# Second node stage of a four-layer GNN: norm of z by fused vector operations with a row sum, variance of x2 from squares on ScalarE

## The chip, the cores and the metric

The kernel runs on one core of a Trainium2 chip. The metric is the time of one execution of the whole program in microseconds (us), as the device measures it; the kernel before has a median of 2761.21 us over three runs.

## The reference, cut to what matters

A graph with 10000 nodes of 512 features and 5000 edges goes through four layers of the form "x = x + layer(relu(layernorm(x)))". The change lies in the node half of the second layer, an attention layer. Its edge half has already left, in a table T1, the sum of messages for each run of edges that end in one node. What the node half computes is this:

```
h  = max(layernorm(x1), 0)                  # the layer's input
z  = out + h                                # out: the sum of messages that reach the node, or 0
z' = (z - mean(z)) / sqrt(var(z) + 1e-5) * gamma + beta
x2 = x1 + z'
rstd2, -mean2 * rstd2                       # of each row of x2, for the layernorm of the next layer
```

The table x2 in HBM holds per node the 512 features and four more columns: dis twice (a node's normalising factor, known from the first stage), dis * rstd2, and -mean2 * dis * rstd2. The third layer reads them.

## The kernel before, in words

The program is a chain of stages with a barrier between them: prepare, then edges and nodes of layer 0, messages, sums and nodes of layer 1 (`layer1_nodes`, lines 1761 to 1963, the stage of the change), edges and nodes of layer 2, and layer 3. `program` (from line 2695) calls them.

`layer1_nodes` takes the nodes in NG = 20 groups of 512 rows: 128 partitions by GROUP = 4 rows j. Nothing is planned by a tool; each engine has its program written out by hand, and semaphores tie them together. Every group g goes through these steps:

- **SyncE** loads the rows of x1 into one of four buffers X (line 1796, four groups ahead) and stores the finished rows from O (line 1802), both in one queue.
- **GpSimd** gathers four sets of rows from T1 into one of three buffers G (line 1819, four indirect DMAs, for the group three ahead, once TensorE is through with the buffer) and adds beta to X in one 128x2048 addition (line 1830). Its loop is: wait for the group's h, addition for g, gather for g + 3.
- **ScalarE** makes four small diagonal matrices D (`present`, line 1842), h = relu of the normed x1 (`norm1`, line 1849), takes the two square roots of each group (`root`, line 1854: of z and of x2), and norms z from PSUM into N (`norm2`, line 1862).
- **TensorE** sums D times G and h in PSUM (lines 1961, 1963), one bank for each row j, eight banks for two groups.
- **VectorE** takes mean and variance of z (`stats2`, lines 1890 and 1894), the factor and shift of the norm (`scale2`, lines 1899 and 1901), multiplies N by gamma (`weigh`, line 1906, 128x2048), adds X into O (`add`, line 1913, 128x2048), copies dis into O (line 1916), takes mean and variance of x2 (`stats3`, lines 1920 and 1924) and works out the last two columns (`scale3`, lines 1930, 1932 and 1935). In its loop over g the order is: stats2 of g + 1, scale3 of g - 1, weigh of g, scale2 of g + 1, add of g, stats3 of g.

Below, "the addition of g" is always GpSimd's line 1830 for group g.

Of the kernel before, what the change touches and what calls it, by code (L numbers as in the profile page):

```python
# [10 lines left out]
ALU = mybir.AluOpType  # L11
ACT = mybir.ActivationFunctionType

P = 128
# [1746 lines left out]
def layer1_nodes(nc, core, a, keep, x1, T1, x2, ahead):  # L1761
# [7 lines left out]
    z_step, z_var, z_std, z_norm, n_ready = (sem("nz_" + n) for n in ("step", "var", "std", "norm", "n"))  # L1769
    res_ready, times_gamma, summed = sem("n_res"), sem("n_gamma"), sem("n_sum")  # L1770
    o_step, o_var, o_std, out_ready = (sem("no_" + n) for n in ("step", "var", "std", "out"))
    stored = [sem("n_st0"), sem("n_st1")]

    with ExitStack() as st:
# [5 lines left out]
        N = sb("N", [P, 2, GROUP, F])  # L1780
        O = sb("O", [P, 2, GROUP, XW])
        two, three_ = core.stats(st, "nz"), core.stats(st, "no")
# [6 lines left out]
        def wide(v):  # L1789
            return over(v[:, :].unsqueeze(1), [P, GROUP, F])  # L1790

        with nc.Block() as block:
            @block.sync
            def _(sp):
                def load(g):
                    sp.dma_start(X[:, g % RX, :, :], group_rows(x1, g, XV)).then_inc(x_loaded[g % RX], 16)

                for b in range(RX):
                    sp.sem_inc(x_loaded[b], 16)
                for g in range(NG):  # L1800
                    sp.wait_ge(out_ready, g + 1)
                    sp.dma_start(group_rows(x2, g, XW), O[:, g % 2, :, :]).then_inc(stored[g % 2], 16)
                    if g + RX < NG:
                        load(g + RX)
                for b in range(2):
                    sp.wait_ge(stored[b], 16 * (NG // 2))

            @block.gpsimd
            def _(pool):
# [17 lines left out]
                for g in range(NG):  # L1827
                    pool.wait_ge(h_ready, GROUP * g + GROUP)
                    pool.sem_inc(go, 1)
                    pool.tensor_tensor(X[:, g % RX, :, 0:F], X[:, g % RX, :, 0:F], wide(beta), ALU.add).then_inc(res_ready, 1)  # L1830
                    if g + RG < NG:
                        gather(g + RG)

            @block.scalar
            def _(act):
# [9 lines left out]
                def norm1(g, rows):  # L1845
                    act.wait_ge(x_loaded[g % RX], 16 * (g // RX + 1))
                    for j in rows:
# [4 lines left out]
                def root(g, s, var, std):  # L1852
                    act.wait_ge(var, GROUP * g + GROUP)
                    act.activation(s["std"][:, both(g)], s["mv"][:, both(g), 1], ACT.Sqrt, bias=keep["eps"][:, 0:1]).then_inc(std, 1)

                def norm2(g):
                    act.wait_ge(z_norm, g + 1)
                    if g >= 2:
                        act.wait_ge(summed, g - 1)
                    for j in range(GROUP):  # L1860
                        i = GROUP * (g % 2) + j
                        act.activation(N[:, g % 2, j, :], z[:, i, :], ACT.Identity, bias=two["shift"][:, i:i + 1],
                                       scale=two["rstd"][:, i:i + 1]).then_inc(n_ready, 1)

                for g in range(2):
                    present(g)
                    norm1(g, range(GROUP))
                root(0, two, z_var, z_std)
                norm2(0)
                for g in range(NG):  # L1870
                    if g:
                        root(g - 1, three_, o_var, o_std)
                    if g + 2 < NG:
                        present(g + 2)
                        norm1(g + 2, (0, 1))
                    if g + 1 < NG:
                        root(g + 1, two, z_var, z_std)
                    if g + 2 < NG:
                        norm1(g + 2, (2, 3))
                    if g + 1 < NG:  # L1880
                        norm2(g + 1)
                root(NG - 1, three_, o_var, o_std)

            @block.vector
            def _(dve):
                def stats2(g):
# [4 lines left out]
                    dve.wait_ge(z_step, 5 * g + 4)  # L1891
# [4 lines left out]
                def scale2(g):  # L1896
                    n = both(g)
                    dve.wait_ge(z_std, g + 1)
                    dve.reciprocal(two["rstd"][:, n], two["std"][:, n]).then_inc(z_step, 1)
                    dve.wait_ge(z_step, 5 * g + 5)  # L1900
                    dve.scalar_tensor_tensor(out=two["shift"][:, n], in0=two["mv"][:, n, 0], scalar=-1.0, in1=two["rstd"][:, n],
                                             op0=ALU.mult, op1=ALU.mult).then_inc(z_norm, 1)

                def weigh(g):
                    dve.wait_ge(n_ready, GROUP * g + GROUP)
                    dve.tensor_tensor(N[:, g % 2, :, :], N[:, g % 2, :, :], wide(gamma), ALU.mult).then_inc(times_gamma, 1)

                def add(g):
# [3 lines left out]
                    dve.wait_ge(times_gamma, g + 1)  # L1912
                    dve.tensor_tensor(O[:, g % 2, :, 0:F], N[:, g % 2, :, :], X[:, g % RX, :, 0:F], ALU.add).then_inc(summed, 1)

                def stats3(g):
                    dve.tensor_copy(O[:, g % 2, :, F:F + 2], over(keep["dis"][:, GROUP * g:GROUP * g + GROUP].unsqueeze(2), [P, GROUP, 2])
                                    ).then_inc(o_step, 1)
                    dve.wait_ge(summed, g + 1)
                    for j in range(GROUP):
                        dve.bn_stats(three_["raw"][:, GROUP * (g % 2) + j, :], O[:, g % 2, j, 0:F]).then_inc(o_step, 1)  # L1920
                    dve.wait_ge(o_step, 7 * g + 5)
                    for j in range(GROUP):
                        i = GROUP * (g % 2) + j
                        dve.bn_aggr(three_["mv"][:, i, :], three_["raw"][:, i, :]).then_inc(o_var, 1)

                def scale3(g):

                    n = both(g)
                    dve.wait_ge(o_std, g + 1)
                    dve.reciprocal(three_["rstd"][:, n], three_["std"][:, n]).then_inc(o_step, 1)  # L1930
                    dve.wait_ge(o_step, 7 * g + 6)
                    dve.tensor_tensor(O[:, g % 2, :, F + 2:F + 3], three_["rstd"][:, n].unsqueeze(2),
                                      keep["dis"][:, GROUP * g:GROUP * g + GROUP].unsqueeze(2), ALU.mult).then_inc(o_step, 1)
                    dve.wait_ge(o_step, 7 * g + 7)
                    dve.scalar_tensor_tensor(out=O[:, g % 2, :, F + 3:XW], in0=three_["mv"][:, n, 0:1], scalar=-1.0,
                                             in1=O[:, g % 2, :, F + 2:F + 3], op0=ALU.mult, op1=ALU.mult).then_inc(out_ready, 1)

                stats2(0)
                scale2(0)
                for g in range(NG):  # L1940
                    if g + 1 < NG:
# [4 lines left out]
                    if g + 1 < NG:  # L1946
                        scale2(g + 1)
                    add(g)
                    stats3(g)
# [3 lines left out]
            def _(pe):  # L1953
                for g in range(NG):
                    pe.wait_ge(run_loaded[g % RG], 64 * (g // RG + 1))
                    pe.wait_ge(d_ready, GROUP * g + GROUP)
                    if g >= 2:
# [859 lines left out]
```

## Time and profile before

| what | value |
|---|---|
| median of three runs | 2761.21 us (2760.06 to 2762.33) |
| profiled execution, span from first to last instruction | 2758.8 us |
| around the span, against the median | 2.4 us |
| busy share of the span: PE, DVE, ACT, POOL | 86%, 57%, 39%, 30% |
| the stage of the change, first ScalarE to last VectorE instruction | 1902.46 to 2158.44 us |

The profiled execution's own time is its span; the three timed runs are listed apart from it. PE is TensorE, DVE VectorE, ACT ScalarE, POOL GpSimd, SP SyncE. The shares are means over stages with different limits, so they say nothing of one stage by themselves. In a timeline row the columns are start, duration, engine, line, operation, out<-in, shapes, count, and in brackets how long the engine had been idle and what ended that. In a row of a group of instructions (by line) durations stand as least/median/greatest in ns, then the first and the last start in us. A row with a count of 4 gives the length of the four together, start of the first to end of the last.

### The profile page before, as it was taken

How to read it: one execution, taken by the hardware profiler on the slowest of the kernel's cores; microseconds unless marked ns; L12 is line 12 of the kernel's file. 1: busy time of each engine (PE TensorE's matmuls, PEld its weight loads, DVE VectorE, ACT ScalarE, POOL GpSimd, SP SyncE). 2: the span in 40 equal slices, each digit the busy share in tenths (PEclk: the TensorE clock that was granted, in tenths of full speed). 3: DMA queues.
4: the chain of work that ended last, by engine and by line, in shares of the span. 5: the costliest groups of instructions: out<-in, count | busy, mean ns of one | idle time of the engine just before them, and what ended most of it. 6: DMA issues, size and time to landing. Idle time of an engine off the chain costs nothing. (4 is left out here: it accounts for less than half of the span.)

```text
span 2758.8 us, 39278 instructions
## 1 busy us (share of the span) xinstructions
PE 2385.2 (86%) x13379; PEld 2039.4 (74%) x13379; DVE 1580.9 (57%) x3064; ACT 1078.2 (39%) x1858; POOL 828.8 (30%) x683
## 2 busy tenths in 40 slices
PE   7889999999999899999999879957776359999476
PEld 7878898989989789999999768855232247777364
DVE  6733232332323566666666544486999567778554
ACT  2234333333433333333333356633665353333332
POOL 1001010101000111111111054345998345665566
PEclk9999999999999899999999989979888679999787
DMA  6101010101001333333333144332565674775444
GB/s 214 48 9 58 19 57 19 57 16 43 27 15 69 114 112 114 111 105 106 121 128 121 67 132 122 92 142 102 203 221 181 202 252 178 264 258 215 147 152 134
DMA packets 117374, 327.38 MB, mean 119 GB/s; under 512 B 24701, under 2 KB 38141, under 8 KB 99243
## 3 DMA queue, kind: packets, MB, share of 16 engines
q1 hardware_dynamic: 73666, 229.26, 23.1%
q0 software_dynamic: 42336, 97.19, 11.8%
q8 instruction: 38, 0.62, 0.1%
q14 instruction: 38, 0.30, 0.0%
q10 hardware_dynamic: 1296, 0.01, 0.0%
HBM read 244.82 MB, written 128.49 MB: 135 GB/s over the span
## 5 line engine op out<-in xcount | busy, mean ns | idle before, releaser
L137 PE MATMUL b_y_ps<-W23h,b_Rh 128*128 128x320 f32 x800 | 249.2, 311 | 0.0
L138 PE MATMUL b_y_ps<-W23l,b_Rh 128*128 128x320 f32 x800 | 246.0, 308 | 0.0
L139 PE MATMUL b_y_ps<-W23h,b_Rl 128*128 128x320 f32 x800 | 246.0, 308 | 0.0
L1055 POOL DMA_INDIRECT c_G<-T,c_idx x80 | 83.5, 1044 | 451.6 <-DVE c_U L1152 429.2
L137 PE MATMUL b_hid_ps<-b_hTh,W1h 128*128 128x512 f32 x500 | 200.0, 400 | 7.9 <-ACT b_Rh L668 7.9
L137 PE MATMUL c_u_ps<-W1h,c_hTh 128*128 128x320 f32 x640 | 201.2, 314 | 1.0 <-DVE c_U L1152 1.0
L138 PE MATMUL b_hid_ps<-b_hTl,W1h 128*128 128x512 f32 x500 | 198.8, 398 | 0.0
L139 PE MATMUL b_hid_ps<-b_hTh,W1l 128*128 128x512 f32 x500 | 198.7, 397 | 0.0
L138 PE MATMUL c_u_ps<-W1l,c_hTh 128*128 128x320 f32 x640 | 197.7, 309 | 0.0
L139 PE MATMUL c_u_ps<-W1h,c_hTl 128*128 128x320 f32 x640 | 197.7, 309 | 0.0
L766 DVE TENSOR_TENSOR b_Rl<-b_R,b_Rh 128x512 fp32r<-128x512 f32 x100 | 69.2, 692 | 224.1 <-ACT b_Rh L668 224.1
L608 POOL DMA_INDIRECT b_X<-in_x,b_idx x32 | 32.3, 1008 | 490.0 <-PE b_tp_ps L869 481.5
L137 PE MATMUL c_o_ps<-W1h,c_zh 128*128 128x512 f32 x400 | 163.2, 408 | 0.0
L138 PE MATMUL c_o_ps<-W1l,c_zh 128*128 128x512 f32 x400 | 158.0, 395 | 0.0
L139 PE MATMUL c_o_ps<-W1h,c_zl 128*128 128x512 f32 x400 | 157.8, 395 | 0.0
L1092 ACT ACTIVATE c_R<-c_tp_ps,c_b 128x512 f32<-128x512 f32 x100 | 68.9, 689 | 223.9 <-PE c_tp_ps L1235 223.9
L791 DVE TENSOR_TENSOR b_Yl<-b_y_ps,b_Yh 128x320 fp32r<-128x320 f32 x80 | 39.3, 491 | 202.8 <-ACT b_Yh L680 202.8
L1961 PE MATMUL n_z_ps<-n_G,n_D 128*128 128x512 f32 x160 | 98.3, 701 | 65.4 <-DMA n_G<-T,slot 35.5
L138 PEld LDWEIGHTS b_y_ps<-W23l,b_Rh 128*128 128x128 f32 x800 | 150.1, 188 | 0.5
L137 PEld LDWEIGHTS b_y_ps<-W23h,b_Rh 128*128 128x128 f32 x800 | 150.0, 188 | 0.4
L139 PEld LDWEIGHTS b_y_ps<-W23h,b_Rl 128*128 128x128 f32 x800 | 149.9, 187 | 0.0
L667 ACT ACTIVATE b_R<-b_hid_ps,b 128x512 f32<-128x512 f32 x100 | 68.7, 687 | 181.3 <-PE b_hid_ps L139 170.8
(417 smaller groups left out, 6955.7 us busy)
## 6 DMA issues: line engine op xcount, KB each, us to landing
b_X<-in_x SPq DMA_DIRECT2D x21, 1024.0 KB, 5.1
x<-n_O SPq DMA_DIRECT2D x20, 1032.0 KB, 4.9
g_X<-x SPq DMA_DIRECT2D x20, 1032.0 KB, 7.0
x<-c_XB SPq DMA_DIRECT2D x20, 1028.0 KB, 4.8
n_X<-x SPq DMA_DIRECT2D x20, 1028.0 KB, 7.5
x<-g_O SPq DMA_DIRECT2D x20, 1024.0 KB, 3.9
c_XB<-in_x SPq DMA_DIRECT2D x19, 1024.0 KB, 5.3
out<-g_B SPq DMA_DIRECT2D x19, 1024.0 KB, 4.8
```

Source lines behind the costliest of these rows:

```text
L137: pe.matmul(out, ah, bh, start=first, stop=False)
L138: pe.matmul(out, ah, bl, start=False, stop=False)
L139: return pe.matmul(out, al, bh, start=False, stop=last)
L608: pool.indirect_dma_start(X[:, i // GROUP, i % GROUP, :], None, a["x"][:, :], bass.IndirectOffsetOnAxis(idx[:, i:i + 1], 0), bounds_check= ...
L667: act.activation(R[:, :], hid[:, m % 2, :], ACT.Relu, bias=l0["b1"][:, m:m + 1]).then_inc(relu_ready, 1)
L766: dve.tensor_tensor(Rl[:, m, :], R[:, :], Rh[:, m, :].bitcast(F32), ALU.subtract).then_inc(hid_lo, 1)
L791: dve.tensor_tensor(Yl[:, t % 2, w], y[:, h, 0:HALF], Yh[:, t % 2, w].bitcast(F32), ALU.subtract).then_inc(y_out[h], 1)
L1055: pool.indirect_dma_start(G[:, i // GROUP, i % GROUP, :], None, T0[:, :], bass.IndirectOffsetOnAxis(idx[:, i:i + 1], 0), bounds_check=ROWS ...
L1092: act.activation(R[:, k % 2, :], tp[:, k % 2, :], ACT.Relu, bias=b3[:, c:c + 1]).then_inc(z_hi, 1)
L1961: pe.matmul(z[:, i, :], D[:, g % 2, j, :], G[g % RG][:, j, :], start=True, stop=False)
```

## The change

`weigh` reads z in PSUM directly: one fused operation for each row j subtracts the mean and multiplies by gamma, into a new buffer W. `add` multiplies W by the reciprocal deviation, adds X, writes O and has the sum of the row written out, one fused operation for each row j; a small operation turns the four sums into minus the mean. ScalarE no longer norms z; it takes the variance of x2 as the sum of squares around that mean, four Square operations that write out their sum (`around_mean`), copies dis, and takes the square root. TensorE waits for `weighed` row by row where it waited for ScalarE's norm of a whole group. VectorE's loop becomes stats2, weigh, scale3 of g - 1, add, all without a group of lead. SyncE issues the load of g + 4 as soon as `add` of g is through, after the store of g - 1. GpSimd's program is unchanged.

```diff
@@ sync
+                def store(g):
+                    sp.wait_ge(out_ready, g + 1)
+                    sp.dma_start(group_rows(x2, g, XW), O[:, g % 2, :, :]).then_inc(stored[g % 2], 16)
...
                 for g in range(NG):
-                    sp.wait_ge(out_ready, g + 1)
-                    sp.dma_start(group_rows(x2, g, XW), O[:, g % 2, :, :]).then_inc(stored[g % 2], 16)
+                    if g:
+                        store(g - 1)
                     if g + RX < NG:
+                        sp.wait_ge(summed, g + 1)
                         load(g + RX)
+                store(NG - 1)
@@ scalar
-                def root(g, s, var, std):
-                    act.wait_ge(var, GROUP * g + GROUP)
-                    act.activation(s["std"][:, both(g)], s["mv"][:, both(g), 1], ACT.Sqrt, bias=keep["eps"][:, 0:1]).then_inc(std, 1)
-
-                def norm2(g):
-                    act.wait_ge(z_norm, g + 1)
...
-                        act.activation(N[:, g % 2, j, :], z[:, i, :], ACT.Identity, bias=two["shift"][:, i:i + 1],
-                                       scale=two["rstd"][:, i:i + 1]).then_inc(n_ready, 1)
+                def root2(g):
+                    act.wait_ge(z_var, GROUP * g + GROUP)
+                    act.activation(two["std"][:, both(g)], two["mv"][:, both(g), 1], ACT.Sqrt, bias=keep["eps"][:, 0:1]).then_inc(z_std, 1)
+
+                def around_mean(g):
+                    for j in range(GROUP):
+                        if j == 0 or g == NG - 1:
+                            act.wait_ge(mean_ready, g + 1 + j)
+                        if g or j >= 2:
+                            act.wait_ge(o_squared, GROUP * g + j - 1)
+                        act.activation(square[:, j % 2, :], O[:, g % 2, j, 0:F], ACT.Square, bias=minus[:, g % 2, j:j + 1],
+                                       accum_out=around[:, g % 2, j:j + 1]).then_inc(o_squared, 1)
+                        if j == 0:
+                            act.copy(O[:, g % 2, :, F:F + 2], over(dis(g), [P, GROUP, 2])).then_inc(dis_ready, 1)
+                    act.wait_ge(o_squared, GROUP * g + GROUP)
+                    act.activation(std3[:, g % 2, :], around[:, g % 2, :], ACT.Sqrt, bias=keep["eps"][:, 0:1],
+                                   scale=1.0 / F).then_inc(o_std, 1)
...
                 for g in range(NG):
...
+                    root2(g)
                     if g + 2 < NG:
                         present(g + 2)
+                        norm1(g + 2)
+                    around_mean(g)
@@ vector
+                def weigh(g):
+                    dve.wait_ge(z_var, GROUP * g + GROUP)
+                    for j in range(GROUP):
+                        i = GROUP * (g % 2) + j
+                        dve.scalar_tensor_tensor(out=W[:, j, :], in0=z[:, i, :], scalar=two["mv"][:, i, 0:1], in1=gamma[:, :],
+                                                 op0=ALU.subtract, op1=ALU.mult).then_inc(weighed, 1)
+
+                def add(g):
                     n = both(g)
                     dve.wait_ge(z_std, g + 1)
+                    dve.reciprocal(two["rstd"][:, n], two["std"][:, n]).then_inc(z_inv, 1)
                     if g >= 2:
                         dve.wait_ge(stored[g % 2], 16 * (g // 2))
                     dve.wait_ge(res_ready, g + 1)
-                    dve.tensor_tensor(O[:, g % 2, :, 0:F], N[:, g % 2, :, :], X[:, g % RX, :, 0:F], ALU.add).then_inc(summed, 1)
...
+                        dve.scalar_tensor_tensor(out=O[:, g % 2, j, 0:F], in0=W[:, j, :], scalar=two["rstd"][:, i:i + 1],
+                                                 in1=X[:, g % RX, j, 0:F], op0=ALU.mult, op1=ALU.add,
+                                                 accum_out=total[:, g % 2, j:j + 1]).then_inc(row_summed, 1)
+                        if g == NG - 1:
+                            dve.wait_ge(row_summed, GROUP * g + j + 1)
+                            dve.tensor_scalar(minus[:, g % 2, j:j + 1], total[:, g % 2, j:j + 1], -1.0 / F, None,
+                                              ALU.mult).then_inc(mean_ready, 1)
+                    if g < NG - 1:
+                        dve.wait_ge(row_summed, GROUP * g + GROUP)
+                        dve.sem_inc(summed, 1)
+                        dve.tensor_scalar(minus[:, g % 2, :], total[:, g % 2, :], -1.0 / F, None, ALU.mult).then_inc(mean_ready, 1)
...
                 for g in range(NG):
-                    if g + 1 < NG:
-                        stats2(g + 1)
+                    stats2(g)
+                    weigh(g)
                     if g:
                         scale3(g - 1)
-                    weigh(g)
-                    if g + 1 < NG:
-                        scale2(g + 1)
                     add(g)
-                    stats3(g)
                 scale3(NG - 1)
@@ tensor
-                    if g >= 2:
-                        pe.wait_ge(n_ready, GROUP * (g - 2) + GROUP)
                     for j in range(GROUP):
                         i = GROUP * (g % 2) + j
+                        if g >= 2:
+                            pe.wait_ge(weighed, GROUP * (g - 2) + j + 1)
```

Not shown: `scale3` keeps its three small operations (reciprocal of std3, times dis, times minus the mean) with the new buffers; `scale2`, `stats3` and the old `weigh` go.

## Rows read from the trace of the kernel before

**Rows 1.** Stretches: length; PE, PEld, DVE, ACT, POOL busy (count); clock, DMA
```profile
1936.00:2118.00 182.00, 133.17 (x256) 54.47 (x256) 179.30 (x379) 115.83 (x222) 164.50 (x81) 0.87 0.63 221
...
2130.30:2158.50 28.20, 0.00 (x0) 0.00 (x0) 26.85 (x55) 6.75 (x12) 0.00 (x0) 0.55 0.27 113
```

**Rows 2.** Timeline of GpSimd over one group of the steady state
```profile
2004.14 4.17 POOL L1830 TENSOR_TENSOR n_X<-n_X,n_beta 128x2048 f32<-128x2048 f32 x1
2008.47 1.02 POOL L1819 DMA_INDIRECT n_G<-T,slot  x1 [0.16 <-issue]
2009.79 1.88 POOL L1819 DMA_INDIRECT n_G<-T,slot  x1 [0.30 <-issue]
2011.97 2.21 POOL L1819 DMA_INDIRECT n_G<-T,slot  x1 [0.30 <-issue]
2014.49 1.00 POOL L1819 DMA_INDIRECT n_G<-T,slot  x1 [0.30 <-issue]
2015.51 4.18 POOL L1830 TENSOR_TENSOR n_X<-n_X,n_beta 128x2048 f32<-128x2048 f32 x1
```

**Rows 3.** Timeline of VectorE over the same group
```profile
2004.78 2.46 DVE L1890 BATCH_NORM_STATS2 nz_raw<-n_z_ps 128x6 f32<-128x512 f32 x4
2007.27 0.38 DVE L1894 BATCH_NORM_AGGREGATE nz_mv<-nz_raw 128x2 f32<-128x6 f32 x4
2007.57 0.14 DVE L1930 RECIPROCAL no_rstd<-no_std 128x4 f32<-128x4 f32 x1
2007.75 0.59 DVE L1932 TENSOR_TENSOR n_O<-no_rstd,dis 128x4 f32<-128x4 f32 x1
2008.37 0.17 DVE L1935 SCALAR_TENSOR_TENSOR n_O<-no_mv,n_O 128x4 f32<-128x4 f32 x1
2008.46 2.33 DVE L1906 TENSOR_TENSOR n_N<-n_N,n_gamma 128x2048 f32<-128x2048 f32 x1
...
2011.02 2.29 DVE L1913 TENSOR_TENSOR n_O<-n_N,n_X 128x2048 f32<-128x2048 f32 x1
...
2013.35 2.47 DVE L1920 BATCH_NORM_STATS2 no_raw<-n_O 128x6 f32<-128x512 f32 x4
```

**Rows 4.** Timeline at the last additions: GpSimd, then VectorE
```profile
2117.85 12.39 POOL L1830 TENSOR_TENSOR n_X<-n_X,n_beta 128x2048 f32<-128x2048 f32 x3
...
2121.46 8.81 DVE L1932 TENSOR_TENSOR n_O<-no_rstd,dis 128x4 f32<-128x4 f32 x1
```

**Rows 5.** Timeline of the next stage: VectorE, then GpSimd
```profile
2178.79 0.68 DVE L2065 TENSOR_TENSOR f_Yl<-f_X,f_Yh 128x516 fp32r<-128x516 f32 x1
2178.80 1.55 POOL L2030 DMA_INDIRECT f_X<-x,src  x1 [0.30 <-DMA f_X<-x,src]
```

**Rows 6.** Timeline of the third layer's node stage: VectorE beside a GpSimd addition
```profile
2369.89 4.65 POOL L2219 TENSOR_TENSOR g_B<-g_O,g_const 128x2048 f32<-128x2048 f32 x1 [3.06 <-DVE g_O L2309]
...
2371.11 0.75 DVE L2300 SCALAR_TENSOR_TENSOR g_o_ps<-g_bias,g_ns,g_o_ps 128x512 f32<-128x512 f32 x1
```

**Rows 7.** Groups by line: the nearest prices, and GpSimd's additions
```profile
L2287 DVE SCALAR_TENSOR_TENSOR g_A<-g_G,dish,g_H_ps x80: 735/740/749, 2270.7 to 2533.7; 128x512 f32<-128x512 f32 x80
...
L1656 DVE SCALAR_TENSOR_TENSOR e_top<-e_left,e_cols,e_top x1: 748/748/748, 1813.6 to 1813.6; 80x512 f32<-80x512 f32 x1
...
L1849 ACT ACTIVATE n_H<-n_X x80: 797/799/816, 1903.6 to 2122.3; 128x512 f32<-128x512 f32 x80
...
L1854 ACT ACT_TABLE_LOAD  x1: 1283/1283/1283, 1910.6 to 1910.6; - x1
...
L1830 POOL TENSOR_TENSOR n_X<-n_X,n_beta x20: 4156/4172/4182, 1923.6 to 2126.1; 128x2048 f32<-128x2048 f32 x20
```

**Rows 8.** Timeline: GpSimd's second addition, and a small operation of ScalarE
```profile
1935.94 4.18 POOL L1830 TENSOR_TENSOR n_X<-n_X,n_beta 128x2048 f32<-128x2048 f32 x1
...
2004.90 0.30 ACT L1854 ACTIVATE no_std<-no_mv,eps 128x4 f32<-128x4 f32 x1 [2.38 <-DVE no_mv L1924]
```

**Rows 9.** DMA issues of the page: KB each, us from issue to landing
```profile
x<-n_O SPq DMA_DIRECT2D x20, 1032.0 KB, 4.9
```

More of the change, by code:

```diff
@@ L1768, in layer1_nodes @@
     d_ready, h_ready, z_ready, go = sem("n_d"), sem("n_h"), sem("n_z"), sem("n_go")
-    z_step, z_var, z_std, z_norm, n_ready = (sem("nz_" + n) for n in ("step", "var", "std", "norm", "n"))
-    res_ready, times_gamma, summed = sem("n_res"), sem("n_gamma"), sem("n_sum")
-    o_step, o_var, o_std, out_ready = (sem("no_" + n) for n in ("step", "var", "std", "out"))
+    z_step, z_var, z_std, z_inv, weighed = (sem("nz_" + n) for n in ("step", "var", "std", "inv", "weighed"))
+    res_ready, row_summed, summed, mean_ready = sem("n_res"), sem("n_row"), sem("n_sum"), sem("n_mean")
+    o_squared, o_std, o_step, dis_ready, out_ready = (sem("no_" + n) for n in ("squared", "std", "step", "dis", "out"))
     stored = [sem("n_st0"), sem("n_st1")]
@@ L1787, in both, with dis @@
             return slice(GROUP * (g % 2), GROUP * (g % 2) + GROUP)
-        def wide(v):
-            return over(v[:, :].unsqueeze(1), [P, GROUP, F])
+        def dis(g):
+            return keep["dis"][:, GROUP * g:GROUP * g + GROUP].unsqueeze(2)
         with nc.Block() as block:
@@ L1829, in _ @@
                     pool.sem_inc(go, 1)
-                    pool.tensor_tensor(X[:, g % RX, :, 0:F], X[:, g % RX, :, 0:F], wide(beta), ALU.add).then_inc(res_ready, 1)
+                    pool.tensor_tensor(X[:, g % RX, :, 0:F], X[:, g % RX, :, 0:F], over(beta[:, :].unsqueeze(1), [P, GROUP, F]),
+                                       ALU.add).then_inc(res_ready, 1)
                     if g + RG < NG:
@@ L1882, in _ @@
-                root(NG - 1, three_, o_var, o_std)
+                        norm1(g + 2)
+                    around_mean(g)
             @block.vector
@@ L1911, in add @@
                     dve.wait_ge(res_ready, g + 1)
-                    dve.wait_ge(times_gamma, g + 1)
-                    dve.tensor_tensor(O[:, g % 2, :, 0:F], N[:, g % 2, :, :], X[:, g % RX, :, 0:F], ALU.add).then_inc(summed, 1)
[L1915 to L1921, printed above, removed]
+                    dve.wait_ge(z_inv, g + 1)
@@ L1931, in scale3 @@
[L1931 to L1936, printed above, removed]
@@ L1938, in _ @@
-                stats2(0)
-                scale2(0)
+                    dve.reciprocal(inv3[:, b, :], std3[:, b, :]).then_inc(o_step, 1)
+                    dve.wait_ge(o_step, 2 * g + 1)
+                    dve.tensor_tensor(O[:, b, :, F + 2:F + 3], inv3[:, b, :].unsqueeze(2), dis(g), ALU.mult).then_inc(o_step, 1)
+                    dve.wait_ge(o_step, 2 * g + 2)
+                    dve.wait_ge(dis_ready, g + 1)
+                    dve.tensor_tensor(O[:, b, :, F + 3:XW], minus[:, b, :].unsqueeze(2), O[:, b, :, F + 2:F + 3],
+                                      ALU.mult).then_inc(out_ready, 1)
```

42 lines of the change are left out of this document (10 added, 32 removed).

## The prediction, made before the changed kernel ran

> **What bounds the kernel now.** I read the stage by stretches first, then the timelines of its two fullest engines, then the rows where one of them stands still. In the stretch from 1936 to 2118 us VectorE is busy for 179.3 of 182 us, GpSimd for 164.5, ScalarE for 115.8 [rows 1]. VectorE looks like the bound, but its timeline says otherwise. The reader is to see line 1932: a 128x4 product takes 0.59 us, where its neighbour of the same size takes 0.17 us [rows 3]. It starts at 2007.75 and ends at 2008.34, 0.03 us after GpSimd's addition ended (2004.14 + 4.17 = 2008.31) [rows 2]. So 0.42 us of VectorE's busy time is a wait for GpSimd. GpSimd waits for nobody: additions start at 2004.14 and 2015.51, a period of 11.37 us, and between them lie only its own operations and issue gaps. From the second addition to the eighteenth the period holds: (2117.85 - 1935.94) / 16 = 11.37 [rows 4, 8]. **GpSimd sets the pace, VectorE follows 0.42 us behind.**
>
> GpSimd's period is not all its own work. Of its four gathers two take 1.02 and 1.00 us, the other two 1.88 and 2.21 [rows 2]; the excess is 0.88 + 1.21 = 2.09 us. The long ones end at 2011.67 and 2014.18, each 0.87 or 0.88 us after one of VectorE's wide operations (2010.79, 2013.31) [rows 3]. The next stage shows the same with an operation of 512 columns: a gather that starts 0.01 us behind line 2065 ends 0.88 us after it [rows 5]. So **a VectorE operation with two SBUF inputs and GpSimd's work shut each other out.** Without those two waits GpSimd's period is 11.37 - 2.09 = 9.28 us.
>
> At the end it costs most. The last three additions run back to back, 12.39 us, and line 1932 stands for 8.81 us through all of it: GpSimd lets nobody in between [rows 4]. Then VectorE works off the rest alone, 28.2 us [rows 1].
>
> What does not collide matters as much: in the third layer's node stage line 2300, with one input in PSUM and one in SBUF, runs its 0.75 us in the middle of a GpSimd addition [rows 6], and in this stage line 1890's four statistics take 2.46 us there [rows 2, 3].
>
> **The change part by part, VectorE.** Statistics of z stay: from 2004.78 to the next start at 2007.57, 2.79 us [rows 3]. Removed are the statistics of x2 (2.47 and a second 0.38), both wide operations (2.33 and 2.29), the copy of dis and the shift. Added are:
> - weigh, four fused operations with z in PSUM. The nearest row is line 2287, 0.74 us, an SBUF and a PSUM input and a pointer scalar [rows 7]. Neighbours overlap by about 0.09 (four of line 1890 at 0.68 in 2.46), so 3 x 0.65 + 0.74 + 0.05 for the wait = 2.75 us. By rows 6 it doesn't collide with GpSimd.
> - add, four fused operations with two SBUF inputs. Line 1656 took 0.75 us without a sum [rows 7], so 2.7 us for four. No row has a sum written out. Bounds: nothing (the sum runs along), or a small operation each, 0.17 us as line 1935; I take 0.1, what one of the four aggregates of line 1894 costs (0.38 / 4), since a sum of one column is nearest to that. Together 3.1 us (2.7 to 3.4).
> - the reciprocal and the mean, 0.2 us each with their waits.
>
> scale3 stays: 2007.57 to 2008.54 less the wait of 0.42 is 0.55 us. The sum is 2.79 + 2.75 + 0.55 + 0.2 + 3.1 + 0.2 = 9.6 us (9.2 to 9.9), against 11.37 - 0.42 = 10.95.
>
> **GpSimd** keeps its program, but its waits change. The addition for g + 1 can now fall beside statistics and weigh, 5.5 us that don't collide and hold its 4.17 [rows 7]. After it come scale3 and add, 3.9 us that collide, beside gathers two and three. Add is four pieces of 0.75 us with the writing of a sum between them, where it was one of 2.3 us. If GpSimd gets in at the end of a piece, a gather waits from nothing to 0.75 us; I take 0.4 for each of two: 9.28 + 0.8 = 10.1 us (9.3 to 10.8). That is over VectorE's 9.6, so **GpSimd remains the bound, at 10.1**, and VectorE stands 0.5 us at scale3.
>
> **ScalarE** now spends 115.83 / 16 = 7.2 us for a group [rows 1]. It loses four norms of z and gains four Squares of the same size, both priced by line 1849 (0.80 us [rows 7]), so that these cancel; new are the sums, from nothing to 0.30 each, a small operation of this engine [rows 8], and a copy of 0.3. It comes to 7.5 to 8.7, below 10.1. The chain through it, mean, Squares, root, 3.3 to 4.5 us, ends in scale3, and VectorE has 5.5 us of statistics and weigh to cover it. If that cover went, the excess would stand ahead of scale3 in every group.
>
> **Queues and moved waits.** SyncE issues the load of g + 4 behind the store of g - 1 and no longer behind that of g; the store keeps its place after scale3 and lands in 4.9 us [rows 9], and add needs that buffer a period later. Nothing is queued behind the new wait on `summed` but the store of g, which comes later anyway. TensorE waits for weigh row by row and has a period of lead; POOL's queue is as before. All this I cost at nothing, hidden by that lead.
>
> **The sum.** The profiled execution's span is 2758.8 us, 2.4 below the median of 2761.2; a difference found in the trace is taken off the median. Sixteen periods: 16 x (11.37 - 10.1) = 20.3. The first, 1923.6 to 1935.94 = 12.3, falls to 10.1: 2.2. The block of three additions stays, with the stall. The last stretch of 28.2 becomes, after the stall: rest of scale3 0.4, then twice add with its two small operations 3.5, statistics and weigh 5.5 and scale3 0.55, then the last add row by row 4.4, one Square, root and scale3 1.9, together 25.9 (24.5 to 27): 2.3. Total 24.8, so 2761.2 - 24.8 = **2736 us**. By the bounds of the costs it goes from 2725 (period 9.5) to 2749 (10.8).
>
> **Rivals.**
> *VectorE doesn't let go.* If the four pieces of add follow each other as GpSimd's additions do, a gather that starts 0.6 us into a block of 3.1 stands for about 2.2: the period is 9.28 + 2.2 = 11.5. Sixteen periods lose 2, the tail gives 2.3: 2761, no change. For it: GpSimd gave no room over 8.81 us [rows 4]. Against: that was the other engine, and the writing of the sum, which reads no tensor, stands between the pieces.
> *The summing operation runs at half rate*, the case on the other side. Its place is add. By the two sizes of plain additions (2.29 us for 2048 columns, 0.68 for about 512 [rows 3, 5]) 512 columns more cost 0.54, so each takes about 1.3 us, add 5.3, VectorE 11.8: it becomes the bound. 16 x 0.43 = 7 lost, 6.5 in the three adds of the tail less 2.3 gained: 2772. It decides from 1.2 us for each piece, (11.37 - 6.5) / 4. Against: line 1656, both inputs in SBUF, took 0.75; but it writes no sum. The Trainium skill, Vector Engine (DVE) Microarchitecture Reference, section Points that are easy to get wrong, says that this operation with two SBUF sources other than bf16 has half the throughput, as no port is left for reading back the accumulator. By that rule the time would be this rival's; the trace contradicts it for line 1656 and is silent with a sum.
> *Square needs another table.* One load took 1.28 us [rows 7]; two in each group put ScalarE at 10.1 to 11.3: 2736 to 2760, by 16 x 1.2 between the ends. Against: relu, identity and square root alternate throughout this stage and one load serves them.
>
> The Trainium skill, VectorE: DVE Perf Modes, section Two Vector instructions with no wait between them, counts an operation that writes out its accumulator as two instructions; no run here shows it yet.
>
> **Chances.** Forecast 0.62, VectorE doesn't let go 0.18, half rate 0.15, table 0.05. A measurement of this kernel tells some 0.2%, 5.5 us, from no change. The forecast and most of the table case are faster, with a little of the second: 0.70. Most of the second is within 0.2%: 0.15. Half rate is slower: 0.15. The range is 2725 to 2761: the forecast's own bounds and the second rival; half rate is left out.
>
> **What would show it.** Right: additions of GpSimd about 10.1 us apart with every gather under 1.8 us; pieces of add at 0.75 us; a wait of VectorE at line 1932's successor of some 0.5 us; weigh never longer than 0.8 beside an addition; ScalarE idle ahead of the Squares; the long stall still there. Wrong: a period of 11.4 with one gather of 3 us (no letting go), pieces of 1.2 us or more (half rate), loads of tables in every group, or add standing for 4 us in a GpSimd addition that slipped in between its pieces.

## The result, and the profile after

The changed kernel takes 2723.44 us (median of four runs, 2722.57 to 2723.62) against 2760.64 us (2759.15 to 2762.33) of the kernel before, measured beside it: a ratio of 0.9864, 95% interval 0.985 to 0.9878. That is a gain of 37.2 us where 24.8 were forecast, and 1.6 us below the low end of the range.

The spans of the two profiled executions are 2758.8 and 2720.8 us. From the first ScalarE to the last VectorE instruction of the stage it is 255.98 us before (1902.46 to 2158.44) and 219.31 after (1901.33 to 2120.64), 36.67 less; the gain lies in this stage. Stages ahead of it start and end up to 7 us apart from one profiled execution to another though their code is the same, so below the length of the stage is given beside each run's time.

The stretches of the stage after the change, from the second addition to the last three, through these, and from there to the end; columns as in [rows 1]:

```profile
1932.00:2083.50 151.50, 119.13 (x250) 48.96 (x250) 143.41 (x400) 119.03 (x303) 133.99 (x81) 0.94 0.76 265
2083.50:2096.00 12.50, 10.56 (x25) 4.14 (x23) 12.38 (x13) 6.39 (x16) 12.44 (x4) 1.00 0.03 9
2096.00:2120.70 24.70, 0.00 (x0) 0.00 (x0) 22.03 (x67) 10.61 (x32) 0.00 (x0) 0.55 0.31 128
```

Timeline of GpSimd after the change: the first two additions, one group of the steady state, and the last three additions. It answers to [rows 2, 4, 8].

```profile
1922.47 4.17 POOL L1839 TENSOR_TENSOR n_X<-n_X,n_beta 128x2048 f32<-128x2048 f32 x1
...
1932.27 4.17 POOL L1839 TENSOR_TENSOR n_X<-n_X,n_beta 128x2048 f32<-128x2048 f32 x1
...
1998.62 4.18 POOL L1839 TENSOR_TENSOR n_X<-n_X,n_beta 128x2048 f32<-128x2048 f32 x1
2002.97 1.01 POOL L1828 DMA_INDIRECT n_G<-T,slot  x1 [0.16 <-issue]
2004.29 1.11 POOL L1828 DMA_INDIRECT n_G<-T,slot  x1 [0.30 <-issue]
2005.70 1.05 POOL L1828 DMA_INDIRECT n_G<-T,slot  x1 [0.30 <-issue]
2007.05 1.00 POOL L1828 DMA_INDIRECT n_G<-T,slot  x1 [0.30 <-issue]
2008.08 4.17 POOL L1839 TENSOR_TENSOR n_X<-n_X,n_beta 128x2048 f32<-128x2048 f32 x1
...
2083.54 12.41 POOL L1839 TENSOR_TENSOR n_X<-n_X,n_beta 128x2048 f32<-128x2048 f32 x3
```

Timeline of VectorE: a product of scale3 (line 1938) in an early group, the same group of the steady state, and the end. It answers to [rows 3, 4]. weigh is line 1906, add line 1920, the mean line 1930 (line 1925 in the last group).

```profile
1945.64 0.40 DVE L1938 TENSOR_TENSOR n_O<-n_inv,dis 128x4 f32<-128x4 f32 x1
...
2002.92 0.17 DVE L1936 RECIPROCAL n_inv<-n_std 128x4 f32<-128x4 f32 x1
2003.12 0.17 DVE L1938 TENSOR_TENSOR n_O<-n_inv,dis 128x4 f32<-128x4 f32 x1
...
2003.40 0.17 DVE L1912 RECIPROCAL nz_rstd<-nz_std 128x4 f32<-128x4 f32 x1
2003.77 0.75 DVE L1920 SCALAR_TENSOR_TENSOR n_O<-n_W,nz_rstd,n_X 128x512 f32<-128x512 f32 x1 [0.20 <-DVE nz_rstd L1912]
2004.45 0.08 DVE L1920 DVE_READ_ACCUMULATOR n_O<-n_W,nz_rstd,n_X 128x1 f32 x1
2004.45 0.75 DVE L1920 SCALAR_TENSOR_TENSOR n_O<-n_W,nz_rstd,n_X 128x512 f32<-128x512 f32 x1
...
2005.12 0.75 DVE L1920 SCALAR_TENSOR_TENSOR n_O<-n_W,nz_rstd,n_X 128x512 f32<-128x512 f32 x1
...
2005.80 0.75 DVE L1920 SCALAR_TENSOR_TENSOR n_O<-n_W,nz_rstd,n_X 128x512 f32<-128x512 f32 x1
...
2006.70 0.17 DVE L1930 TENSOR_SCALAR n_minus<-n_total 128x4 f32<-128x4 f32 x1
2006.78 2.48 DVE L1896 BATCH_NORM_STATS2 nz_raw<-n_z_ps 128x6 f32<-128x512 f32 x4
2009.30 0.38 DVE L1900 BATCH_NORM_AGGREGATE nz_mv<-nz_raw 128x2 f32<-128x6 f32 x4
2009.71 2.73 DVE L1906 SCALAR_TENSOR_TENSOR n_W<-n_z_ps,nz_mv,n_gamma 128x512 f32<-128x512 f32 x4
2012.36 0.17 DVE L1936 RECIPROCAL n_inv<-n_std 128x4 f32<-128x4 f32 x1
...
2088.04 7.95 DVE L1938 TENSOR_TENSOR n_O<-n_inv,dis 128x4 f32<-128x4 f32 x1
...
2117.06 0.74 DVE L1920 SCALAR_TENSOR_TENSOR n_O<-n_W,nz_rstd,n_X 128x512 f32<-128x512 f32 x1
...
2117.92 0.74 DVE L1920 SCALAR_TENSOR_TENSOR n_O<-n_W,nz_rstd,n_X 128x512 f32<-128x512 f32 x1
...
2120.47 0.17 DVE L1941 TENSOR_TENSOR n_O<-n_minus,n_O 128x4 f32<-128x4 f32 x1
```

Groups by line of the stage after: busy time, mean ns of one, then the engine's idle time before them and what ended it.

```profile
L1872 ACT ACTIVATE n_square<-n_O,n_minus 128x512 f32<-128x512 f32 x80 | 57.1, 714 | 57.0 <-DVE n_minus L1930 53.2 <-DVE n_minus L1925 3.7
...
L1864 ACT ACT_TABLE_LOAD x1 | 1.3, 1283 | 0.0
```

What the reader is to see. The period is (2083.54 - 1932.27) / 16 = 9.454 us, where it was 11.37. VectorE's line 1936 stands at 2002.92 and 2012.36, 9.44 us apart, and the product behind it takes 0.17 us: it waits for nobody. GpSimd's gathers take 1.01, 1.11, 1.05 and 1.00 us, so that of its 2.09 us of waits [rows 2] 0.15 are left. The second gather starts 0.23 us ahead of the end of add's first piece (2003.77 + 0.75 = 2004.52) and ends 0.88 us behind it; the third starts 0.17 us ahead of the end of the third piece (2005.87) and also ends 0.88 us behind. The difference goes off term by term:

| part of the stage | before, us | after, us | gain, us | forecast, us |
|---|---|---|---|---|
| first to second addition | 12.3 | 9.80 | 2.5 | 2.2 |
| sixteen periods | 16 x 11.37 | 16 x 9.454 | 30.7 | 20.3 |
| block of three additions | 12.39 | 12.41 | 0 | 0 |
| end of the stall to the end of the stage | 28.2 | 24.65 | 3.5 | 2.3 |

The sum is 36.7 us. Up to the first addition both kernels take 21.1 us from the start of the stage.

### The profile page after: what moved, and what is told of

It reads as the page before. It is cut to its first block and busy times, and to the rows that moved or that the text cites. A ratio compares the mean times of both kernels' runs of the same rounds, so it can differ in the third digit from the quotient of the medians.

```text
span 2720.8 us, 39462 instructions
## 1 busy us (share of the span) xinstructions
PE 2367.6 (87%) x13379; PEld 2031.6 (75%) x13379; DVE 1534.7 (56%) x3087; ACT 1083.1 (40%) x1958; POOL 796.7 (29%) x683
## 3 DMA queue, kind: packets, MB, share of 16 engines
q0 software_dynamic: 42336, 97.19, 12.4%
## 5 line engine op out<-in xcount | busy, mean ns | idle before, releaser
L137 PE MATMUL b_y_ps<-W23h,b_Rh 128*128 128x320 f32 x800 | 249.2, 312 | 0.0
L680 ACT CAST b_Yh<-b_y_ps 128x320 fp32r<-128x320 f32 x80 | 34.1, 426 | 249.4 <-PE b_y_ps L139 249.4
```

Of the source, the lines that this page charges most:

```text
L137: pe.matmul(out, ah, bh, start=first, stop=False)
L680: act.copy(Yh[:, t % 2, h * HALF:(h + 1) * HALF], y[:, h, 0:HALF]).then_inc(y_hi, 1)
```

## The experiments

All runs stand beside the kernel before on the same chip, 2762.5 to 2763.2 us there. Stage lengths are those of the profiled execution, from the first ScalarE to the last VectorE instruction, for the changed kernel 219.3. Where no range stands beside a time, it is that of a single execution. One execution of the whole program doesn't resolve 3 us: two sets of runs of the changed kernel itself have medians of 2723.44 and 2728.68 us, with a stage of 219.3 us in both profiles. The period is the spacing of GpSimd's additions.

**More work on VectorE.** A memset ahead of weigh:

```diff
+        spare = sb("spare", [P, 258])
...
                 def weigh(g):
+                    dve.memset(spare[:, :], 0.0)
                     dve.wait_ge(z_var, GROUP * g + GROUP)
```

> A memset of 258 columns (0.27 us, some 0.2 of it not overlapped) is added to VectorE ahead of weigh in every group. Theory A, VectorE sets the pace of the changed kernel with 9.44 us of its own work and GpSimd fits itself in: the spacing of GpSimd's additions grows from 9.45 to about 9.65 us and its gathers wait 0.35 us in a group instead of 0.15; the whole goes to about 2727 us. Theory B, GpSimd sets the pace (9.28 us and 0.15 of waits) and VectorE has slack: spacing stays 9.45, whole 2723 to 2724.

Measured: 2723.91 us, stage 223.1, period (2089.60 - 1934.69) / 16 = 9.68. A period near the 9.65 that more work on VectorE should give came out, but not by that mechanism, so this run tells nothing for it. The memset of 0.27 us lay mostly in the gap ahead of weigh: from the aggregates to scale3 it was 3.09 us instead of 3.06. Instead scale3's product took 0.38 us, 0.21 over its 0.17, behind GpSimd's addition, and the second gather 1.34 instead of 1.1. The kernel ran in a second rhythm, in which GpSimd sets the pace and VectorE stands 0.2 us.

**No row sum.** The mean of z stands in for the mean of x2, and add writes no sum:

```diff
-                                                 in1=X[:, g % RX, j, 0:F], op0=ALU.mult, op1=ALU.add,
-                                                 accum_out=total[:, g % 2, j:j + 1]).then_inc(row_summed, 1)
+                                                 in1=X[:, g % RX, j, 0:F], op0=ALU.mult, op1=ALU.add).then_inc(row_summed, 1)
...
-                        dve.tensor_scalar(minus[:, g % 2, :], total[:, g % 2, :], -1.0 / F, None, ALU.mult).then_inc(mean_ready, 1)
+                        dve.tensor_scalar(minus[:, g % 2, :], two["mv"][:, n, 0], -1.0, None, ALU.mult).then_inc(mean_ready, 1)
```

> The changed kernel without the writing of the row sum (minus the mean of z stands in for the mean of x2, so the variance is around a wrong mean). If the sum costs what the profile's separate rows say, 0.08 us each: VectorE's own work falls from 9.44 to 9.1 us, GpSimd becomes the bound and the spacing of additions falls to 9.3 to 9.6. If that row lies beside the next operation and costs nothing: the pieces stay 0.67 us apart and the spacing stays within 0.1 us of 9.45. Whole 2720 to 2725 us either way.

Measured: 2729.42 us, which neither case expected, stage 222.3, period 9.64, no gain from leaving the sum out. Its VectorE timeline, the product of scale3 and add:

```profile
2006.32 0.40 DVE L1937 TENSOR_TENSOR n_O<-n_inv,dis 128x4 f32<-128x4 f32 x1
...
2007.21 2.74 DVE L1920 SCALAR_TENSOR_TENSOR n_O<-n_W,nz_rstd,n_X 128x512 f32<-128x512 f32 x4 [0.20 <-DVE nz_rstd L1912]
```

and its GpSimd timeline in that group:

```profile
2006.84 1.01 POOL L1828 DMA_INDIRECT n_G<-T,slot  x1 [0.16 <-issue]
2008.16 1.33 POOL L1828 DMA_INDIRECT n_G<-T,slot  x1 [0.30 <-issue]
2009.80 1.02 POOL L1828 DMA_INDIRECT n_G<-T,slot  x1 [0.30 <-issue]
```

Four pieces take 2.74 us without the sum; with it they take 2005.80 + 0.75 - 2003.77 = 2.78. **The sum costs nothing that matters.** The stage is 3.0 us longer because this kernel, too, stays in the second rhythm, where the second gather waits 0.3 us; the other half of the 6 us lies outside the stage, in code that is the same. The changed kernel began in that rhythm (the product took 0.40 at 1945.64, with additions 9.56 and 9.68 us apart) and left it when one add began 0.4 us late, at 1956.60. Its second profile shows the same at the same group. What made that add late isn't named by the profile and stays open.

**One wide add.** In place of the four pieces one plain addition of W and X, without the factor 1/std and the sum:

```diff
-                    for j in range(GROUP):
-                        i = GROUP * (g % 2) + j
-                        dve.scalar_tensor_tensor(out=O[:, g % 2, j, 0:F], in0=W[:, j, :], scalar=two["rstd"][:, i:i + 1],
...
+                    dve.tensor_tensor(O[:, g % 2, :, 0:F], W[:, :, :], X[:, g % RX, :, 0:F], ALU.add).then_inc(row_summed, 1)
...
```

> The changed kernel, with the four fused additions replaced by one plain addition of 2048 columns (2.29 us); left out are the factor of z's deviation and the sum of the row (minus the mean of z stands in). VectorE's own work falls to about 9.0 us. Theory D, a gather that meets an operation of VectorE with two SBUF inputs stands until its end, so that the pieces of 0.75 us are what keeps the gathers' waits short: one gather in each group waits 1.5 to 1.8 us, spacing 10.8 to 11.0, whole about 2747 us, slower although VectorE has less to do. Rival: GpSimd is no longer hindered, for another reason than the pieces: spacing 9.3 or less, whole about 2718 us.

Measured: 2739.17 us, stage 237.9, period (2101.89 - 1933.73) / 16 = 10.51, slower as theory D has it, though VectorE has less to do. GpSimd's second gather again, in the timeline:

```profile
2001.30 1.02 POOL L1828 DMA_INDIRECT n_G<-T,slot  x1 [0.16 <-issue]
2002.62 2.20 POOL L1828 DMA_INDIRECT n_G<-T,slot  x1 [0.30 <-issue]
```

and VectorE:

```profile
1999.46 1.71 DVE L1933 TENSOR_TENSOR n_O<-n_inv,dis 128x4 f32<-128x4 f32 x1
...
2001.66 2.29 DVE L1918 TENSOR_TENSOR n_O<-n_W,n_X 128x2048 f32<-128x2048 f32 x1 [0.20 <-DVE nz_rstd L1912]
```

The gather stands until 0.87 us after the wide operation (2003.95), 1.2 us over its own time, and the product of scale3 stands 1.5 us for the addition: GpSimd is the bound again. The four pieces are worth some 1.0 us in each group.

**Statistics of x2 back on VectorE**, the fused norm kept; add without its sum, `bn_stats` and `bn_aggr` behind it, no Squares:

```diff
+                    for j in range(GROUP):
+                        dve.bn_stats(three_["raw"][:, GROUP * (g % 2) + j, :], O[:, g % 2, j, 0:F]).then_inc(o_raw, 1)
...
-                        act.activation(square[:, j % 2, :], O[:, g % 2, j, 0:F], ACT.Square, bias=minus[:, g % 2, j:j + 1],
-                                       accum_out=around[:, g % 2, j:j + 1]).then_inc(o_squared, 1)
```

> The changed kernel with mean and variance of x2 taken on VectorE again (four statistics and four aggregates, 2.47 + 0.4 us a group) and no Squares on ScalarE and no row sum; the fused norm stays. Theory A (VectorE sets the pace): its own work grows to about 12.2 us, spacing 12.1 to 12.3, and the last groups take 2.8 us longer each: about 2775 us, slower than the kernel before. Rival, the fused norm by itself brings the gain: spacing below 11.37, whole below 2755 us.

Measured: 2847.45 us, stage 339.3, period 16.2 once it has settled, 84 us slower than the kernel before and 72 over theory A. VectorE and then GpSimd, in the first group of that kind:

```profile
1965.56 6.65 DVE L1913 SCALAR_TENSOR_TENSOR n_O<-n_W,nz_rstd,n_X 128x512 f32<-128x512 f32 x4 [0.20 <-DVE nz_rstd L1905]
```

```profile
1966.53 4.46 POOL L1841 TENSOR_TENSOR n_X<-n_X,n_beta 128x2048 f32<-128x2048 f32 x1 [2.27 <-ACT n_H L1861]
```

The four pieces of add take 6.65 us instead of 2.74, as an addition lies inside them; below, this is the slip. Without these 3.9 us the period would be 12.3 us, an estimate from these rows, close to theory A's 12.2 and over the 11.37 of the kernel before. So the fused norm alone would bring no gain; no run took the slip away here.

**The kernel before with its wide operations in pieces**, the reverse question:

```diff
-                    dve.tensor_tensor(O[:, g % 2, :, 0:F], N[:, g % 2, :, :], X[:, g % RX, :, 0:F], ALU.add).then_inc(summed, 1)
+                    for j in range(GROUP):
+                        dve.tensor_tensor(O[:, g % 2, j, 0:F], N[:, g % 2, j, :], X[:, g % RX, j, 0:F], ALU.add).then_inc(summed, 1)
```

and the same for `weigh`, with the waits on `summed` and `times_gamma` counting pieces.

> The kernel before, with both wide operations of VectorE (times gamma, plus x1) cut into four of 512 columns, nothing else. Theory A (the gain is VectorE's lighter work; pieces alone only move the bound to VectorE, whose own work is then 10.95 + 0.3 us): spacing 11.2 to 11.3 us, whole about 2758 us. Theory C (the gain is that pieces let GpSimd in): spacing 9.4 to 10 us, whole about 2735 us.

Measured: 2821.48 us, stage 314.7, 58 us slower than the kernel before. Its timelines, VectorE and then GpSimd:

```profile
2004.88 6.45 DVE L1907 TENSOR_TENSOR n_N<-n_N,n_gamma 128x512 f32<-128x512 f32 x4
```

```profile
2006.43 4.36 POOL L1830 TENSOR_TENSOR n_X<-n_X,n_beta 128x2048 f32<-128x2048 f32 x1 [3.43 <-ACT n_H L1849]
```

The addition starts between two pieces, and the next piece stands for it, 4.65 us instead of 0.68. The kernel is slower than either theory has it. With short pieces GpSimd runs faster than VectorE, gains on it in each group (additions 9.6 to 10.6 us apart up to 1978.78), and from then on waits for ScalarE's h, which releases it in the middle of `weigh`: 15.3 us for each group.

**Less work on GpSimd**, beta added to three of four rows:

```diff
-                    pool.tensor_tensor(X[:, g % RX, :, 0:F], X[:, g % RX, :, 0:F], over(beta[:, :].unsqueeze(1), [P, GROUP, F]),
+                    pool.tensor_tensor(X[:, g % RX, 0:3, 0:F], X[:, g % RX, 0:3, 0:F], over(beta[:, :].unsqueeze(1), [P, 3, F]),
```

> Beta is added to three of four rows only, so that each addition of GpSimd takes about 3.13 us instead of 4.17; the output lacks beta in every fourth row. Theory A (VectorE sets the pace): the spacing of additions stays 9.4 to 9.5 us, GpSimd idles or its gathers wait about 1 us more in a group; only the back-to-back additions at the end shrink, by 3 us: about 2720 us. Theory B (GpSimd sets the pace): spacing falls by up to 1 us to 8.4 to 8.7, whole about 2707 us.

Measured: 2752.35 us, stage 249.2, 29 us more than the changed kernel, which neither theory expected: less work, and slower. Its timelines where it begins, VectorE and then GpSimd:

```profile
2002.80 0.74 DVE L1920 SCALAR_TENSOR_TENSOR n_O<-n_W,nz_rstd,n_X 128x512 f32<-128x512 f32 x1
2003.70 3.38 DVE L1930 TENSOR_SCALAR n_minus<-n_total 128x4 f32<-128x4 f32 x1
```

```profile
1995.00 3.27 POOL L1839 TENSOR_TENSOR n_X<-n_X,n_beta 128x1536 f32<-128x1536 f32 x1
...
2003.77 3.27 POOL L1839 TENSOR_TENSOR n_X<-n_X,n_beta 128x1536 f32<-128x1536 f32 x1
```

Up to there additions are 8.4 to 8.9 us apart, less than VectorE's 9.44. Then one has caught up with add, and the 128x4 mean stands 3.38 us. From the second group after it on the spacing is 12.4 to 12.8 us, and a piece of add stands in its turn (3.74 us at 2015.43). This is the last item of the prediction's list of what would make it wrong, the addition that slips in between the pieces. Three kernels so far show it, so the next two take the slip alone away from two of them.

**The same with a gate**: the addition of g waits until add of g - 1 is through.

```diff
                     pool.wait_ge(h_ready, GROUP * g + GROUP)
+                    if g:
+                        pool.wait_ge(mean_ready, g)
```

> As pool_less (beta added to three of the four rows j only, so the output lacks beta in every fourth row), and GpSimd's addition of g now waits until VectorE's add of g - 1 is through (a wait on mean_ready). Theory E (pool_less lost its time because the shorter GpSimd program ran ahead, so that an addition came in between two instructions of add, and VectorE stood for it): with the wait an addition falls beside statistics and weigh alone, no operation of VectorE is over 1.2 us but the wide groups, VectorE sets the pace at 9.4 to 9.5 us a group, the long stall at the end goes too, and the time is 2715 to 2724 us, some 30 us less than pool_less. Rival F (the loss has another source, a late h or TensorE, and the wait only adds to it): spacing stays over 11 us and the time at 2750 us or above.

Measured: 2717.04 us (2712.75 to 2718.98), ratio 0.9835 (0.9818 to 0.9851), stage 209.3: 35 us less than without the gate, by a wait that was added. GpSimd's timeline, where the brackets now hold its waiting:

```profile
2002.26 1.00 POOL L1828 DMA_INDIRECT n_G<-T,slot  x1 [0.30 <-issue]
2003.57 1.00 POOL L1828 DMA_INDIRECT n_G<-T,slot  x1 [0.30 <-issue]
2004.87 1.12 POOL L1828 DMA_INDIRECT n_G<-T,slot  x1 [0.30 <-issue]
2006.97 3.25 POOL L1841 TENSOR_TENSOR n_X<-n_X,n_beta 128x1536 f32<-128x1536 f32 x1 [0.98 <-issue]
...
2016.41 3.26 POOL L1841 TENSOR_TENSOR n_X<-n_X,n_beta 128x1536 f32<-128x1536 f32 x1 [0.97 <-issue]
```

The period is 9.44 us, and GpSimd has 1 us to spare in each. The loss was the slip, and 9.44 us is VectorE's own work: with GpSimd well out of the way it is the same as in the changed kernel. Theory E holds, and rival F falls.

**The pieces of the kernel before with a gate**, on `summed`:

```diff
                     pool.wait_ge(h_ready, GROUP * g + GROUP)
+                    if g:
+                        pool.wait_ge(summed, GROUP * g)
```

> As before_pieces (the kernel before with both wide operations cut into four of 512 columns), and GpSimd's addition of g now waits until VectorE's add of g - 1 is through. Theory E: no addition comes in between pieces any more; VectorE's own work is 10.95 us and 0.8 to 0.9 for eight pieces at 0.67 to 0.75 in place of 2.33 + 2.29, so the spacing is 11.4 to 12.0 and the time 2755 to 2775 us, some 50 us less than before_pieces; no gain over the kernel before, so that the pieces alone bring nothing and VectorE's shorter work is what the change needs. Rival F (the pieces themselves are what costs): spacing over 13 us and 2795 us or above.

Measured: 2756.15 us (2752.86 to 2756.93), ratio 0.9973 (0.9962 to 0.9985), stage 248.2. The period is 11.34 us, practically that of the kernel before (11.37), now set by VectorE, whose two sets of pieces take 2.49 and 2.50 us, with GpSimd waiting 1.93 us in each:

```profile
2002.61 4.15 POOL L1832 TENSOR_TENSOR n_X<-n_X,n_beta 128x2048 f32<-128x2048 f32 x1 [1.93 <-issue]
```

The stage gains 7.8 us: 4.7 from the eighteenth addition on, where the long stall is gone, 2.6 in the first three periods, and 0.5 in the fourteen between, which are 11.34 us against 11.37. So pieces alone bring no period under 11.3: **the change needs VectorE's shorter work, and that work needs the short waits of the pieces.**

**The stall at the end**, in the changed kernel: the last two additions wait for add of the group before.

```diff
                     pool.wait_ge(h_ready, GROUP * g + GROUP)
+                    if g >= NG - 2:
+                        pool.wait_ge(summed, g)
```

> The changed kernel, with GpSimd waiting ahead of its additions 18 and 19 until VectorE is through with add of 17 and 18, so that these additions run beside statistics and weigh. Theory: the stand of 7.95 us of the 128x4 product goes (to at most 0.5 us), and the stage ends 7.5 to 8 us earlier: about 2716 us. Rival: the wait only moves, since add of 18 and 19 then waits for its addition, and the time stays 2723 us.

Measured: 2720.12 us (2717.68 to 2723.39), ratio 0.9842 (0.9828 to 0.9855), stage 211.6, 7.7 us shorter; the product of scale3 takes 0.17 us to the end. The stage began 5.6 us later in this profile than in that of the changed kernel, so both were run again on one chip.

> The changed kernel as it stands, on the same chip as the next run. Both theories: 2723 us, a ratio of 0.986 to the kernel before on this chip, additions 9.45 us apart, a stall of 7.9 us at the end.

> The changed kernel with the wait that keeps the last two additions of GpSimd behind VectorE's add of the group before, on the same chip as the run of the changed kernel. If the stall at the end lay on the path (theory C), its 7.8 us come off in part: 3 to 8 us below the changed kernel on the same chip, with the stage 7 to 8 us shorter from the first addition to its end. If other work hides it: within 1.5 us of the changed kernel.

Measured: the changed kernel 2728.68 us (2725.62 to 2730.25), ratio 0.9874 (0.9857 to 0.989), stage 219.3; with the two waits 2723.38 (2717.11 to 2726.33), ratio 0.9851 (0.9835 to 0.9868), stage 211.5. GpSimd's timeline with the waits:

```profile
2089.69 4.17 POOL L1841 TENSOR_TENSOR n_X<-n_X,n_beta 128x2048 f32<-128x2048 f32 x1
2097.84 4.17 POOL L1841 TENSOR_TENSOR n_X<-n_X,n_beta 128x2048 f32<-128x2048 f32 x1 [3.98 <-DVEq L1931]
2107.28 4.16 POOL L1841 TENSOR_TENSOR n_X<-n_X,n_beta 128x2048 f32<-128x2048 f32 x1 [5.26 <-issue]
```

The stage is 7.7 or 7.8 us shorter in both pairs, and the median 5.3 us lower on one chip. The two ratio intervals overlap (0.9857 to 0.9868), so in the whole time the gain is not clear of the noise, and it rests on the stage. Among the kernels with the whole computation this one has the lowest ratio in both of its sets of runs.

**Additions one group earlier**, with the same two waits:

```diff
                 gather(0)
                 for g in range(1, RG):
+                    if g == RG - 1:
+                        plus_beta(0)
...
+                for g in range(NG - RG):
+                    plus_beta(g + 1)
+                    gather(g + RG)
...
```

> As the kernel with the waits at the end, and GpSimd does each addition one step earlier: the first ahead of the third set of gathers, each later one ahead of the gathers that it followed. Theory A: VectorE's wait of 4.0 us for the first addition goes, and as VectorE sets the pace the gain stays: about 2712 us. Rival: the additions now fall on add, where they stop VectorE for up to 4.17 us, or gathers come too late for TensorE: 2716 us or more.

Measured: 2723.68 us (2722.62 to 2726.86), ratio 0.9859 (0.9844 to 0.9874), stage 215.3, longer than with the waits alone. VectorE's wait for the first addition is gone, but gathers now come behind an addition more, and in the third group VectorE stands 3.3 us for TensorE, and then 4.5 us at the product of scale3 (4.67 us at 1949.52) until GpSimd's addition is through.

## Why the prediction was wrong in size and in the bound after

**The direction and the bound of before held.** VectorE's work fell by more than a tenth, the waits of the gathers shrank, the stall at the end stayed (7.95 us against 8.81 [rows 4]), and the parts of the stage add up as the prediction laid them out.

**The step that failed is GpSimd's: "a gather waits from nothing to 0.75 us; I take 0.4 for each of two".** The runs show 0.10 and 0.04. 0.4 is about the mean over chance starts, but the starts are not left to chance. Gathers two and three start 1.41 us apart, the second's own wait among it, and two pieces of add last 1.35 (2003.77 to 2005.12): a gather that has met the end of a piece finds the next one's end close by. With 0.8 us the forecast had GpSimd at 10.1 and as the bound; with 0.15 it needs 9.28 + 0.15 = 9.43, no more than VectorE, and **VectorE sets the pace at 9.44**, as the gated run with 1 us of spare time on GpSimd shows. Of the 11.9 us missed, 16 x (10.1 - 9.6) = 8.0 come from this step, since without it the forecast would have had VectorE's 9.6 as the bound, and 16 x (9.6 - 9.45) = 2.4 from VectorE's own terms; the forecast wait of 0.5 us at scale3 went with GpSimd as the bound. That the gathers' 0.15 us just fill what GpSimd's 9.28 leaves of 9.44 fits an engine that gets ahead until its gathers stand, but no run shows this by itself. The bounds that the prediction gave the two engines, 9.3 and 9.2 us at the low end, held the measured period; its sum went no lower than 9.5, so the time fell out below the range.

**VectorE's terms were near.** Forecast 9.6 us, found 9.44. Statistics and the wait of weigh 2.93 (2.79 and 0.05), weigh to scale3 2.65 (2.70), scale3 0.48 (0.55), reciprocal and wait 0.37 (0.2), add to the mean 2.93 and to the next statistics 0.08 (3.1 and 0.2). The sum of the row was over-priced at 0.1 for each piece: pieces are 0.675 us apart with it.

**The tail was over-priced by 1.2 us.** The last add, row by row, was put at 4.4; its pieces are 0.86 us apart (2117.06, 2117.92), some 3.5 in all. The last 0.3 us are those of the first period, 9.80 instead of 10.1.

**ScalarE** cost nothing, as forecast: a Square takes 0.714 us, the engine is busy 119.03 / 16 = 7.4 us in each group, just under the 7.5 to 8.7 forecast, and idle 57.0 us in all ahead of the Squares; one table load serves the stage. That rival fell. **Queues and moved waits** cost nothing that the profile names: VectorE stands for TensorE only in the first group, for GpSimd's result only at the first addition, and for no DMA.

**Half rate fell.** Pieces with a sum take 0.75 us, as line 1656 without one [rows 7]. The rule of the Trainium skill, Vector Engine (DVE) Microarchitecture Reference, section Points that are easy to get wrong, that such an operation runs at half throughput, is not borne out by these rows; the measurement decides.

**"VectorE doesn't let go" fell for pieces and holds for one wide operation**: 2.20 us for the gather beside 2.29 us of add, and 1.05 to 1.11 beside four pieces. What the prediction named without a price, the slip of an addition, did not happen here but lay close: GpSimd's own work of 9.28 us is only 0.16 under VectorE's. With 0.9 us less on GpSimd it happens, at 29 us more than the changed kernel, and with the statistics of x2 back on VectorE, at 124 more.

## What to carry to other kernels

Two engines that shut each other out fall into a rhythm, so a wait between them isn't a mean over chance starts: lay the starts of one over the instruction ends of the other, and expect no less than the larger of the two own works: here that was 9.44 us, and in the second rhythm 0.2 more. Then ask which of the two is faster without waits: if it is the one with the long operation (here 4.2 us), and by more than its short waits take up, it runs ahead and gets in between the other's short pieces: 0.16 us were taken up here, some 1 us were not. A wait that keeps it behind the other's last piece can make the kernel faster, by 35 us in one pair of runs here. Cutting an operation into pieces shortens the other engine's waits and opens gaps for it in one and the same step.

## What was not expected of the hardware

- **A wait that speeds up.** The addition, 0.07 us behind the start of a 128x4 operation of VectorE, made that operation take 3.38 us instead of 0.17. The Trainium skill, SBUF — State Buffer, section Who interferes with whom, says that the shared ports go to one of the two for a whole instruction, and that a `tensor_scalar` can take part in this; both agree with this row. It also says that whoever issues first has them; here VectorE's row starts first and stands, so by rows the start alone doesn't decide.
- **A gather let in costs VectorE nothing**: pieces stay 0.675 us apart while two gathers find their way between them, and a gather ends 0.87 or 0.88 us after the piece, or the wide operation, for which it waited.
- **The sum is an instruction of its own in the trace**, 0.08 us on VectorE, and lies on top of the next piece. That agrees with the Trainium skill, VectorE: DVE Perf Modes, section Two Vector instructions with no wait between them, which counts such an operation as two.
- **Two rhythms of one program**: periods of 9.44 and 9.64 to 9.68 us, with the second gather at 1.1 or 1.33 us. Over 16 periods that is 3.2 to 3.8 us, as much as many an edit brings; the stage of the changed kernel took 219.3 us in both of its profiles, and 222.3 and 223.1 in the two kernels that stayed in the slower rhythm.
